# Paired statistics, joined sums and identity products in a routed transformer block

## What was changed

- Statistics of two token tiles are taken by one `bn_stats` on an interleaved view (`p (z e) -> p e z`, so the even elements are one tile and the odd ones the other); its six results are used directly, and `bn_aggr` and VectorE's part of `h_var` go. GpSimd scales the sum of squares and adds epsilon.
- In chunks 0 to 2, heads 1 and 4 (`VIA`) get `C h + b` copied out of PSUM by ScalarE and the product with `Dx` by GpSimd; elsewhere VectorE does both in one operation, as before.
- VectorE's partial sum of heads is not added to `acc` any more; TensorE multiplies both by `Wout` into the same bank, four more products for each chunk.
- In the final pass TensorE adds the three parts by products with the identity into four PSUM banks, after twelve short products that fill the time of the load; every chunk has its own buffers.
- A one-column Gelu on ScalarE (`early`) stands right behind `u_turn`; `ORDER` is another list.

```diff
+        f_t, res = o_t[:, 1, 0:B, :], o_t[:, 1, B:2 * B, :]
+        fins = [pa, pb, pu, pv]
+        VIA = [(1, 4)] * (B - 1) + [()]
 # GpSimd
             def rstd(rs, mv, nm, var_ready, n, done):
-                shifted = nc.gpsimd.tensor_scalar(out=rs, in0=mv[:, :, 1], scalar1=EPS, scalar2=None, op0=ALU.add)
+                shifted = nc.gpsimd.tensor_scalar(out=rs, in0=mv[:, :, 2], scalar1=1.0 / P, scalar2=EPS, op0=ALU.mult,
+                                                  op1=ALU.add)
...
+            def head_out(c, h):
+                if h in VIA[c]:
+                    pool.wait_ge(y_sb, outs(c, h)[1] + 1)
+                    nc.gpsimd.tensor_tensor(out=o_t[:, c % 2, h, :], in0=y_t[:, :], in1=dx[:, c % 2, :],
+                                            op=ALU.mult).then_inc(o_pl, 1)
             def h_var(c, k):
-                pool.wait_ge(var_h, c * HH + k + 1)
+                pool.wait_ge(o_bn, c * H + PARTS[k][1])
+                link(nc.gpsimd.tensor_scalar(out=ve_h[:, half], in0=st_h[:, half, 2], scalar1=1.0 / P, scalar2=EPS,
+                                             op0=ALU.mult, op1=ALU.add))
...
-            def fin_add(c):
-                if c < 2:
-                    pool.wait_ge(z_in[c], 16)
-                    pool.wait_ge(sh_sb, c + 1)
-                    nc.gpsimd.tensor_tensor(out=z_both[:, c, 1, :], in0=z_both[:, c, 1, :],
-                                            in1=sh[:, c, :, :].rearrange("p t e -> p (t e)"),
-                                            op=ALU.add).then_inc(z_sum, 1)
 # TensorE
             def head_out(c, h):
-                wait(pe, o_sb, c * H + h)
+                if h > 0 and h - 1 in VIA[c]:
+                    pe.wait_ge(y_sb, outs(c, h)[1])
+                else:
+                    wait(pe, o_sb, outs(c, h)[0])
             def z(c):
                 bias_row(bank(c, 0), 0)
                 pe.wait_ge(whole, c + 1)
+                for t in range(T):
+                    nc.tensor.matmul(bank(c, 0)[:, tile(t)], o_t[:, c % 2, OWN[c][0], tile(t)],
+                                     w_nat[:, NATIVE_AT["wout", 0, 0], :], start=False, stop=False)
+                pe.wait_ge(summed, adds(c))
...
+            def fin_add(c):
+                if c == 0:
+                    pe.wait_ge(sh_sb, B)
+                    for k in range(B):
+                        nc.tensor.matmul(fins[k][:, :], ident(), sh[:, k, :, :].rearrange("p t e -> p (t e)"),
+                                         start=True, stop=False)
+                    for k in range(STIR):                      # STIR = 12
+                        bias_row(p_s, 0, True)
+                pe.wait_ge(z_in[c], 16)
+                nc.tensor.matmul(fins[c][:, :], ident(), z_both[:, c, 0, :], start=False, stop=False)
+                nc.tensor.matmul(fins[c][:, :], ident(), z_both[:, c, 1, :], start=False, stop=True).then_inc(z_sum, 1)
 # ScalarE
+            def head_out(c, h):
+                if h in VIA[c]:
+                    act.wait_ge(c_mm, c * H + h + 1)
+                    wait(act, o_pl, outs(c, h)[1])
+                    nc.scalar.activation(y_t[:, :], pc[:, :], ACT.Identity, bias=col(C_B + h)).then_inc(y_sb, 1)
             def u_turn(c):
...
+                nc.scalar.activation(early[:, :], con[:, C_ID:C_ID + 1], ACT.Gelu)
 # VectorE
-            def stats(src, st, mv, ready):
-                for t in range(T):
-                    ins = nc.vector.bn_stats(out=st[:, t, :], in_=src(t))
-                link(ins)
-                for t in range(T):
-                    ins = nc.vector.bn_aggr(out=mv[:, t, :], in_=st[:, t, :])
+            def stats(src, mv, ready):
+                for k in range(0, T, 2):
+                    ins = nc.vector.bn_stats(out=mv[:, k:k + 2, :].rearrange("p z s -> p (z s)"),
+                                             in_=src(k).rearrange("p (z e) -> p e z", z=2))
                 ins.then_inc(ready, 1)
             def turn(c, h):
-                for t in range(T):
-                    ins = nc.vector.bn_stats(out=st_h[:, h0 * T + t * (h1 - h0) + h - h0, :], in_=pt[:, tile(t)])
+                for k in range(0, T, 2):
+                    ins = nc.vector.bn_stats(out=st[:, k:k + 2, h - h0, :],
+                                             in_=pt[:, two(k)].rearrange("p (z e) -> p e z", z=2))
                 ins.then_inc(o_bn, 1)
-            def h_var(c, k):        # six small operations, gone
...
             def scale(c, h):
-                if h == H - 1:
-                    dve.wait_ge(summed, adds(c))
-                    v_tt(acc[:, c % 2, :], acc[:, c % 2, :], heads_[:, own, :], ALU.add).then_inc(whole, 1)
...
             def fin_sum(c):
-                total = f_t[:, c % 2, :]
...
-                    link(v_tt(total, z_both[:, c, 0, :], z_both[:, c, 1, :], ALU.add))
-                    link(v_tt(total, total, sh[:, c, :, :].rearrange("p t e -> p (t e)"), ALU.add))
-                stats(lambda t: total[:, tile(t)], st_b, mv_b[:, c % 2], var_o)
+                dve.wait_ge(z_sum, c + 1)
+                stats(lambda t: fins[c][:, two(t)], mv_o[:, c], var_o)
```

More of the change, by code:

```diff
@@ L72 @@
 HH = len(PARTS)
+STIR = 12
 XS = 8
@@ L90 @@
[L90 to L124, removed]
@@ L125 @@
-    b_down:34 b_load:38 b_turn:37 b_up:36 b_out:32 b_down:35 b_out:33 b_turn:38 b_up:37 b_down:36 b_out:34 b_up:38
-    b_down:37 b_out:35 b_out:36 b_down:38 b_out:37 b_out:38 fin_add:0 fin_add:1 fin_sum:0 fin_add:2 fin_sum:1
-    fin_out:0 fin_add:3 fin_sum:2 fin_out:1 fin_sum:3 fin_out:2 fin_out:3
+    x_stats:0 x_norm:0 weights:0 weights:1 weights:2 x_turn:0 weights:3 selectors dx:0 gate_a:0:0 gate_b:0:0
+    gate_a:0:1 gate_b:0:1 x_stats:1 gate_a:0:2 out:0:0 weights:4 gate_b:0:2 gate_a:0:3 bias_sum gate_b:0:3 out:0:1
@@ new lines @@
+    gate_a:0:4 turn:0:0 gate_b:0:4 bias_thirds gate_a:0:5 x_norm:1 out:0:2 gate_b:0:5 gate_a:0:6 out:0:3 gate_b:0:6
+    turn:0:1 acc_start:0 gate_a:0:7 gate_b:0:7 out:0:4 x_turn:1 turn:0:2 weights:5 out:0:5 dx:1 turn:0:3 gate_a:1:0
+    turn:0:4 out:0:6 turn:0:5 out:0:7 turn:0:6 gate_b:1:0 h_var:0:0 gate_a:1:1 turn:0:7 gate_b:1:1 gate_a:1:2
+    out:1:0 h_pack:0:0 h_var:0:1 h_pack:0:1 gate_b:1:2 gate_a:1:3 out:1:1 gate_b:1:3 h_turn:0 scale:0:0 gate_a:1:4
+    scale:0:1 turn:1:0 out:1:2 scale:0:2 scale:0:3 scale:0:4 scale:0:5 scale:0:6 gate_a:1:5 scale:0:7 turn:1:1
@@ new lines @@
+    out:1:3 gate_b:1:4 z:0 weights:6 out:1:4 gate_a:1:6 u:0 gate_b:1:5 turn:1:2 u_turn:0 gate_b:1:6 out:1:5
+    x_stats:2 turn:1:3 ffn_up:0 gate_a:1:7 gate_b:1:7 x_norm:2 x_stats:3 ffn_down:0 turn:1:4 x_turn:2 proj:0 out:1:6
+    acc_start:1 turn:1:5 h_var:1:0 dx:2 out:1:7 turn:1:6 attention:0 gate_a:2:0 gate_b:2:0 turn:1:7 h_pack:1:0
+    gate_a:2:1 gate_b:2:1 gate_a:2:2 h_var:1:1 gate_b:2:2 x1_norm:0 out:2:0 gate_a:2:3 h_pack:1:1 gate_b:2:3
+    x1_turn:0 gate_a:2:4 h_turn:1 route:0 x2_split:0 gate_b:2:4 out:2:1 gate_a:2:5 rank:0 sh_up:0:0 place:0
@@ new lines @@
+    gate_b:2:5 sh_up:0:1 gate_a:2:6 deal:0 sh_up:0:2 sh_up:0:3 turn:2:0 gate_b:2:6 sh_down:0 turn:2:1 scale:1:0
+    out:2:2 scale:1:1 scale:1:2 gate_a:2:7 x_norm:3 scale:1:3 out:2:3 scale:1:4 scale:1:5 scale:1:6 scale:1:7
+    gate_b:2:7 turn:2:2 x_turn:3 z:1 u:1 out:2:4 dx:3 out:2:5 turn:2:3 gate_a:3:0 u_turn:1 out:2:6 turn:2:4
+    gate_b:3:0 ffn_up:1 turn:2:5 h_var:2:0 ffn_down:1 gate_a:3:1 proj:1 acc_start:2 turn:2:6 out:2:7 gate_b:3:1
+    attention:1 gate_a:3:2 out:3:0 turn:2:7 gate_b:3:2 h_var:2:1 h_pack:2:0 gate_a:3:3 x1_norm:1 out:3:1 h_pack:2:1
@@ new lines @@
+    gate_b:3:3 x1_turn:1 gate_a:3:4 route:1 x2_split:1 gate_a:3:5 out:3:2 h_turn:2 rank:1 sh_up:1:0 place:1
+    gate_b:3:4 turn:3:0 sh_up:1:1 sh_up:1:2 deal:1 out:3:3 sh_up:1:3 slots:0 turn:3:1 gate_b:3:5 sh_down:1 b_load:0
+    turn:3:2 scale:2:0 out:3:4 scale:2:1 turn:3:3 scale:2:2 gate_a:3:6 b_load:1 scale:2:3 out:3:5 gate_a:3:7
+    scale:2:4 b_turn:0 b_load:2 scale:2:5 scale:2:6 b_turn:1 b_up:0 scale:2:7 b_load:3 turn:3:4 b_turn:2 gate_b:3:6
+    b_up:1 b_load:4 b_down:0 b_load:5 z:2 b_load:6 b_turn:3 acc_start:3 b_up:2 b_down:1 u:2 gate_b:3:7 out:3:6
@@ new lines @@
+    b_turn:4 b_up:3 turn:3:5 h_var:3:0 u_turn:2 b_down:2 out:3:7 turn:3:6 h_pack:3:0 ffn_up:2 turn:3:7 h_var:3:1
+    b_turn:5 ffn_down:2 h_pack:3:1 b_out:0 b_up:4 proj:2 h_turn:3 b_down:3 b_turn:6 b_load:7 b_out:1 scale:3:0
+    b_load:8 scale:3:1 attention:2 b_up:5 b_down:4 scale:3:2 scale:3:3 b_turn:7 x1_norm:2 b_up:6 scale:3:4 scale:3:5
+    scale:3:6 scale:3:7 x1_turn:2 b_down:5 b_out:2 route:2 x2_split:2 z:3 b_turn:8 b_up:7 b_out:3 deal:2 rank:2
+    b_down:6 b_up:8 sh_up:2:0 place:2 sh_up:2:1 b_out:4 u:3 u_turn:3 b_down:7 slots:1 ffn_up:3 b_load:9 ffn_down:3
@@ new lines @@
+    proj:3 sh_up:2:2 b_down:8 b_out:5 b_out:6 attention:3 b_load:10 b_load:11 b_turn:9 b_turn:10 b_up:9 b_out:7
+    sh_up:2:3 b_load:12 b_turn:11 b_out:8 b_load:13 x1_norm:3 b_up:10 b_load:14 b_down:9 b_out:9 x1_turn:3 b_turn:12
```

(120 more changed lines are left out.)

40 lines of the change are left out of this document (13 added, 27 removed).

## The program it belongs to

```python
# x: 4 sequences x 512 tokens x 128 channels, all float32
def attention(emb):                                  # 8 heads
    a  = tanh(emb @ Wa[h].T + Wa_b[h]);  bg = emb @ Wb[h].T + Wb_b[h]
    hs = scan over the tokens of: h = a * h + bg
    Dx = emb @ D_w.T + D_b
    out = ln((hs @ C_w[h].T + C_b[h]) * Dx) * hn_g[h] + hn_b[h]
    sum_heads = (Dx + sum over h of head_w[h] * out[h]) / 8
    z = sum_heads @ Wout_w.T + Wout_b
    u = z + ln(z) * norm_g + norm_b
    return (u + gelu(u @ ffn1.T + b1) @ ffn2.T + b2) @ proj_w.T + proj_b

def ffn(x):                                          # 8 experts and a shared one, top 2 by router
    return shared(x) + sum over the two chosen e of gate[e] * expert_e(x)

x = x + ln(attention(ln(x)))
x = x + ln(ffn(ln(x)))
```

## Where the time went without the edit

| | before |
|---|---|
| median of 3 runs | 359.72 us (359.4 to 363.74) |
| the profiled execution's own time | 356.65 us |
| its span | 354.8 us |
| PE busy | 275.0 us (77%) |
| DVE busy | 237.1 us (67%) |
| ACT busy | 184.4 us (52%) |
| POOL busy | 193.5 us (55%) |
| TensorE's granted clock, mean | 0.953 |

### One profiled run, no edit

One profiled execution on the slowest core, in us unless ns is written; L12 is line 12 of the kernel. 1 busy time (PEld: TensorE's weight loads), 2 busy tenths in 40 slices (PEclk: granted clock), 3 DMA queues, 4 the chain that ended last, 5 costly groups with the idle time before them and its releaser, 6 DMA issues.

```text
span 354.8 us, 5944 instructions
## 1 busy us (share of the span) xinstructions
PE 275.0 (77%) x1544; PEld 205.4 (58%) x1544; DVE 237.1 (67%) x813; ACT 184.4 (52%) x416; POOL 193.5 (55%) x226
## 2 busy tenths in 40 slices
PE   0798777789799868977988897888989899996000
PEld 0565434555468436634856665865878799996000
DVE  3589889998985989499889779952543122221274
ACT  2565243373676517256325756483577187886031
POOL 4899348314927831443764458566537544555452
PEclk9999999999999989999999999899999999999555
DMA  7699950000000000000332111025331567671612
GB/s 209 217 331 407 391 198 1 1 2 1 0 2 30 31 0 2 0 0 2 111 107 78 44 45 32 16 52 179 92 90 53 189 185 202 162 218 36 237 47 72
DMA packets 23219, 36.11 MB, mean 102 GB/s; under 512 B 3614, under 2 KB 13186, under 8 KB 23058
## 3 DMA queue, kind: packets, MB, share of 16 engines
q1 hardware_dynamic: 20914, 31.49, 28.2%
q0 software_dynamic: 2272, 4.24, 3.5%
HBM read 21.82 MB, written 14.34 MB: 102 GB/s over the span
## 4 chain that ended last, share of the span: by engine, by line
PE 33%; DVE 28%; POOL 13%; issue 10%; DMA 7%; ACT 6%; SPq 1%; DVEq 0%; ACTq 0%; POOLq 0%
DVE o_t L1045 6%; PE ps L847 6%; PE ps L867 4%; DVE o_t L1118 4%; PE ps L812 3%; POOL rs_h L561 3%; PE ps L685 3%; PE ps L756 3%; PE ps L647 3%; DVE st_h L1129 2%; DMA xs<-x_rows 2%; POOL x_rows L608 2%; DVE o_t L1051 2%; PE ps L641 2%; DVE tok L1051 2%
## 5 line engine op out<-in xcount | busy, mean ns | idle before, releaser
L617 POOL DMA_INDIRECT y_rows<-b_y,xs x39 | 38.9, 998 | 32.2 <-ACT b_y L1019 27.8
L1011 ACT ACTIVATE b_g<-ps,par 128x128 f32<-128x128 f32 x156 | 44.4, 369 | 15.9 <-PE ps L847 15.8
L1118 DVE TENSOR_TENSOR_SCAN o_t<-a_t,b_t 128x512 f32<-128x512 f32 x32 | 41.8, 1312 | 6.9 <-ACT b_t L948 6.9
L867 PE MATMUL ps<-e_dn,b_g 128*128 x312 | 42.1, 278 | 1.9 <-ACT b_g L1011 0.7
L847 PE MATMUL ps<-bx,w_raw 128*128 128x128 f32 x312 | 42.6, 280 | 0.7 <-ACT b_g L1011 0.6
L1045 DVE TENSOR_TENSOR b_yb<-ps,bdn 128x128 f32<-128x128 f32 x39 | 11.3, 290 | 47.3 <-PE ps L867 47.0
L867 PEld LDWEIGHTS ps<-e_dn,b_g 128*128 128x128 f32 x312 | 38.4, 191 | 3.9 <-issue 3.5
L685 PE MATMUL ps<-o_t,w_nat 128*128 128x512 f32 x64 | 34.7, 624 | 7.4 <-DVE o_t L1051 7.2
L847 PEld LDWEIGHTS ps<-bx,w_raw 128*128 128x128 f32 x312 | 38.9, 194 | 2.5 <-issue 1.7
L641 PE MATMUL ps<-xT_hi,w_hi 128*128 128x512 f32 x72 | 35.7, 496 | 4.8 <-DVE xT_lo L1045 1.6
L944 ACT ACTIVATE a_t<-ps,par 128x512 f32<-128x512 f32 x32 | 22.0, 687 | 33.4 <-PE ps L643 29.4
(11 more groups left out here) (239 smaller groups left out, 576.2 us busy)
## 6 DMA issues: line engine op xcount, KB each, us to landing
w_raw<-weights SPq DMA_DIRECT2D x45, 256.0 KB, 3.1
x_rows<-blank SPq DMA_DIRECT2D x16, 520.0 KB, 6.9
xs<-x_rows SPq DMA_DIRECT2D x39, 65.0 KB, 2.8
e_dn<-native SPq DMA_DIRECT2D x1, 2048.0 KB, 11.7
o_t<-y_rows SPq DMA_DIRECT2D x4, 512.0 KB, 4.8
x_all<-emb SPq DMA_DIRECT2D x4, 256.0 KB, 7.9
out<-a_t SPq DMA_DIRECT2D x4, 256.0 KB, 2.3
w_nat<-native SPq DMA_DIRECT2D x1, 640.0 KB, 3.8
```

The source lines that it names most:

```text
L617: nc.gpsimd.indirect_dma_start(out=y_rows, out_offset=bass.IndirectOffsetOnAxis(ap=xs[:, s % XS, E:E + 1].bitcast(u32), axis=0), in_=b_y[: ...
L867: ins = nc.tensor.matmul(dst, b_g[:, s % 2, tile(j)], e_dn[:, bass.ds(e * F + j, 1), :], start=(j == 0), stop=(j == F - 1))
L1011: nc.scalar.activation(b_g[:, s % 2, tile(j)], u_bank(s)[:, tile(j)], ACT.Gelu_apprx_tanh, bias=par[:, bass.ds(e * F + (FC_B + F + j), 1)] ...
L1118: nc.vector.tensor_tensor_scan(out=o_t[:, c % 2, h, :], data0=a_t[:, h % 2, :], data1=b_t[:, h % 2, :], initial=0.0, op0=ALU.mult, op1=ALU ...
```

## Timing with the edit

The edit saved 4.4% of the run time.

| | before | after |
|---|---|---|
| median (4 runs each) | 360.71 us (359.4 to 363.74) | 345.11 us (343.81 to 347.35) |
| ratio, 95% interval | | 0.956 (0.948 to 0.965) |
| span of the profiled execution | 354.8 us | 342.0 us |
| TensorE's granted clock, mean | 0.953 | 0.979 |
| PE, DVE, ACT, POOL busy | 275.0, 237.1, 184.4, 193.5 us | 289.8, 211.7, 188.7, 197.9 us |

The kernel is faster by 4.4%. The two traces differ by 12.8 us, less than the medians do (15.6 us), as the profiled execution of before (356.65 us) lay under its median. Of the 12.8 us, 10.4 lie ahead of the last slot's end and 2.3 behind it. Chunk 0 gained next to nothing (0.5 us), chunk 1 brought 5.5 us more.

A forecast was written before the change was run, and what follows sets the result against it. Up to about 240 us VectorE and TensorE were to bound the kernel together, then TensorE alone to 330 us, then the final pass's chain. 359.7 less 9 (first part) less 6.6 (final pass) gave 344 us, range 335 to 353.

The forecast's parts named there:

- No single engine is full up to 240 us, then TensorE alone sets the pace, so the first part alone is shortened: Before the final pass: VectorE and TensorE alternate to about 240 us, TensorE alone paces to 330; VectorE's relief shortens only the former.
- VectorE is relieved of 29 us: Up to about 240 us: statistics, products, additions and small operations taken off VectorE come to some 29 us.
- The heads' statistics: On VectorE: half of the 128 head statistics go, each remaining one longer, saving about 5.6 of 28.2 us.
- the six products: On VectorE: six of the 32 products at 735 ns go, saving 4.4 us.
- The four dropped additions: On VectorE: the four last additions to acc go, saving 3.7 us.
- The small operations: On VectorE: aggregation of other statistics, six steps of head variance and joined copies, estimated at 15 us saved.
- A third of it reaches the end, 9 us: First part: a third of VectorE's 29 us relief shortens the kernel, 9 us.
- The final pass falls from 18.1 to 11.5 us: Final pass: TensorE sums, no aggregation and a buffer per chunk cut 18.1 to 11.5 us, giving 6.6 us.
- The range, 335 to 353 us, low if half of VectorE's relief counts: Whole kernel: low end if half of VectorE's relief counts, high end if TensorE holds the first part.
- The rival, slower by the path of heads 1 and 4 and a fallen clock: TensorE limits the first part, which grows about 8 us; final pass gains only 2; 366 us; slower by over 2%: 0.04.
- The fallen clock: Rival's final-pass part: the clock falls ahead of the identity products, and the pass gains only 2 us.
- The longer path of heads 1 and 4: Rival's first-part claim: copy, then GpSimd delays transposes, TensorE stands behind them; the first part grows by about 8 us.

## Review

### Why the prediction came out, and where its steps did not

The forecast was 344 us, reached from 359.7 us, the median of the kernel before at that time; measured were 345.11 us against 360.71. Main cause of the gain: **the paired statistics, with the head variance moved from VectorE to GpSimd, together with an order list made for them**. With the statistics put back the changed kernel took 363.95 us (ratio to the kernel before 1.015), with the old list put back 364.74 us (1.014), with both as changed 345.11 (0.956). By themselves in the old kernel the statistics gave 2.4% (352.87 us against 359.52), and the new list cost 3.8% (372.06 us). The two are thus not a sum. No kernel had the two without the rest of the change, so what the pair gives alone was not measured. And under the old list the whole change lost where the statistics alone gained, so that list does not fit the other parts of the change either.

What goes wrong when one of the two is missing is seen in chunk 0. For a VectorE that has the variances to form, the new list puts the next chunk's scan ahead of the first one and the packing of the first root ahead of the second. With the variance on GpSimd the first reciprocal root started at 43.0 us, right behind the statistics; with VectorE's six steps in the new list it started at 49.2 us. In the kernel before it started at 41.8 us, so the list does not make chunk 0 faster: its second FFN products start at 78.0 us against 78.5. The gain shows from chunk 1 on (137.8 against 143.8 us) and was not traced to single waits. Of the 18.8 us between 345.11 and 363.95, a part is clock: up to the second FFN products of chunk 0 the same 233 products took TensorE 63.8 us in place of 58.6, at a granted clock of 0.92 in place of 1.00. How the rest divides into waits and into the 17 us that VectorE is busy more was not separated.

- *No single engine is full up to 240 us, then TensorE alone sets the pace, so the first part alone is shortened.* Right in the main: the last slot's end came 10.4 us earlier (325.5 to 315.0 us), and 8.7 of them are there when the last round's first load starts (278.8 to 270.0 us). Of the clock in this part the forecast said nothing: it was 0.83 in two stretches of 10 us in the kernel before (125 to 135 and 220 to 230 us) and 1.00 in the changed one. That is some 6.8 us at half clock, by my estimate from these figures worth up to 3.4 us.
- *VectorE is relieved of 29 us.* Too much: up to the last slot it was busy 204.4 us in place of 224.1, so 19.7. The heads' statistics gave 4.1 in place of 5.6 us (417 ns for a pair, 282 for one), the six products 4.3 in place of 4.4. The four dropped additions gave 1.5 net in place of 3.7, as the nine left went from 957 to 1,197 ns each. The small operations were not overrated: aggregations (6.0 us), the six steps (8.7) and the copies (2.6) gave 17.3 by the times of their groups in place of 15. Two things were left out. Five groups of operations that the change does not touch grew by 5.5 us together, one of them from 3.4 to 4.9 us. And operations overlap on VectorE: the groups of the kernel before add up to some 243 us where it was busy 224.1, so a sum of group times is more than busy time.
- *A third of it reaches the end, 9 us.* The sum was near (10.4 us), but half of 19.7 and not a third of 29, and not by that reason alone. With the statistics alone in the old kernel VectorE was busy 17.1 us less and the last slot ended 4.0 us earlier. The one-column Gelu, which moves ScalarE's table load of 1.28 us ahead of the small FFN, was not in the forecast at all. Without it the kernel took 348.89 us (0.975): 3.8 us more by the medians. In its trace TensorE waited 3.0 us more for the Gelus, and 1.0 us went to a stretch at half clock that the changed kernel's trace does not have. And the list was given no part, though its effect is the largest of all with the statistics.
- *The final pass falls from 18.1 to 11.5 us.* This term was mis-sized: it took 16.0 us. The clock had fallen to 1.2 GHz when the routed rows came, so the first two chunks' sums took 3.6 and 2.5 us from start to start (322.74, 326.31, 328.85) in place of 1.7; with products of 128 rows in the wait the clock stayed at 2.4 GHz and the pass took 13.6 us. Of what is still over the forecast, GpSimd's row of small operations is the limit, with 1.9 to 2.3 us from one chunk's root to the next.
- *The range, 335 to 353 us, low if half of VectorE's relief counts.* Half of 29 us and the final pass's 6.6 give 338.6 us; nothing named leads to 335.
- *The rival, slower by the path of heads 1 and 4 and a fallen clock.* The fallen clock came true, worth 2.4 us in the traces; by the times of the kernels (343.23 us with the clock held, ratio 0.958, against 345.11, 0.956) nothing is clear of noise. The longer path of heads 1 and 4 (copy on ScalarE, product on GpSimd) did not slow the kernel under the new list (347.03 us with VectorE doing them), while under the old one TensorE waited 3.7 us for GpSimd at head 1.

The near hit is so in part luck, and a balance: the final pass gave less, and a table load, the clock and the list gave what was not counted. In the traces the two parts gave 10.4 and 2.1 us, not 9 and 6.6; the 15.6 us between the medians, which the forecast's 15.6 meets so well, is 2.8 us more than the traces differ by.

### What to carry to other kernels

Where engines walk through fixed lists, a small step taken off an engine no longer stands behind that engine's other waits, and the list has to be redone for it. Judge split and list together: here the statistics alone won 2.4%, the new list alone lost 3.8%, the whole change with the old list lost 1.4%, and all of it won 4.4%. Taking 17.1 us of work off VectorE under the old list brought 6.7 us; putting 17 us back under the new list cost 18.8. A first use of another ScalarE function can be worth a tiny call of it at an idle place (here 3.8 us). A wait ahead of TensorE's last products can be filled with products that are seen to hold its clock; here that shortened the final pass by 2.4 us in the trace, and the kernel by nothing clear of noise.
